# One unread float32r product in each unit of the first head's maxima

**Profile.** One profiled execution on the slowest core, in us unless ns is written; L12 is line 12 of the kernel. 1 busy time (PEld: TensorE's weight loads), 2 busy tenths in 40 slices (PEclk: granted clock), 3 DMA queues, 4 the chain that ended last, 5 costly groups with the idle time before them and its releaser, 6 DMA issues. The chain is left out here.

```text
span 933.3 us, 18760 instructions
## 1 busy us (share of the span) xinstructions
PE 816.8 (88%) x7638; PEld 608.1 (65%) x7638; DVE 644.3 (69%) x1085; ACT 511.0 (55%) x729; POOL 104.0 (11%) x102
## 2 busy tenths in 40 slices
PE   4899999999999999558759669999999999999655
PEld 3676666676766776348438537777777777776454
DVE  3667698787887878762234485888888888867331
ACT  1676786967769677512111014677667767674100
POOL 1313223132231321000001000000000000000010
PEclk9999999999999999678558855999999999999656
DMA  3286645675548554329393453889779898520000
GB/s 105 70 220 159 158 157 132 181 175 152 170 109 209 140 159 132 52 88 384 66 159 135 94 123 78 173 190 190 176 152 212 164 187 197 127 92 2 0 1 6
DMA packets 67466, 127.76 MB, mean 137 GB/s; under 512 B 10859, under 2 KB 38509, under 8 KB 66607
## 3 DMA queue, kind: packets, MB, share of 16 engines
q1 hardware_dynamic: 67380, 126.57, 55.1%
HBM read 86.97 MB, written 39.57 MB: 136 GB/s over the span
## 5 line engine op out<-in xcount | busy, mean ns | idle before, releaser
L1775 DVE TENSOR_REDUCE unit_max<-bank 128x1 f32<-128x512 f32 (+1 forms) x390 | 238.4, 655 | 42.3 <-PE bank L956 39.9
L1300 ACT ACTIVATE prob<-bank 128x1024 f32<-128x1024 f32 (+1 forms) x208 | 192.3, 973 | 88.3 <-PE bank L980 88.2
L980 PEld LDWEIGHTS bank<-q_stack,k_stack 49*128 49x128 f32 x1568 | 107.6, 196 | 16.0 <-ACT q_stack L1292 7.4
L956 PE MATMUL bank<-k_stack,q_stack 49*128 49x512 f32 (+1 forms) x416 | 106.6, 510 | 11.4 <-DVE unit_max L1771 5.7
L996 PE MATMUL bank<-prob,vals 128*32 128x128 f32 x3136 | 113.4, 283 | 1.5 <-issue 1.5
L980 PE MATMUL bank<-q_stack,k_stack 49*128 49x128 f32 x1568 | 107.6, 276 | 3.8 <-ACT q_stack L1292 3.4
L996 PEld LDWEIGHTS bank<-prob,vals 128*32 128x32 f32 x3136 | 83.8, 112 | 25.7 <-issue 22.0
L709 PE MATMUL bank<-eh,hw 128*128 128x512 f32 (+1 forms) x200 | 94.1, 595 | 2.5 <-DVE logits L1489 2.5
L680 PE MATMUL bank<-hc_high,w_high 128*128 128x512 f32 (+1 forms) x200 | 82.1, 411 | 9.8 <-ACT hc_high L1148 7.5
L1161 ACT ACTIVATE eh<-normed,hw 128x512 f32<-128x512 f32 (+1 forms) x100 | 80.1, 805 | 0.2 <-DVE normed L1479 0.2
L680 PE MATMUL bank<-hc_high,w_low 128*128 128x512 f32 (+1 forms) x200 | 79.6, 399 | 0.0
(11 more groups left out here) (307 smaller groups left out, 1163.6 us busy)
## 6 DMA issues: line engine op xcount, KB each, us to landing
k_stack<-k_scratch SPq DMA_DIRECT2D x288, 96.0 KB, 4.9
vals<-v_scratch SPq DMA_DIRECT2D x16, 833.0 KB, 5.4
v_scratch<-vst SPq DMA_DIRECT2D x12, 1088.0 KB, 11.6
hc_raw<-in_ctx_t SPq DMA_DIRECT2D x24, 512.0 KB, 4.2
k_scratch<-k_high SPq DMA_DIRECT2D x24, 512.0 KB, 5.0
k_scratch<-k_low SPq DMA_DIRECT2D x24, 512.0 KB, 5.9
k_stack<-k_scratch SPq DMA_DIRECT2D x96, 104.0 KB, 3.7
w_ffn<-in_l SPq DMA_DIRECT2D x4, 1920.0 KB, 15.6
```

Source lines behind the costliest of these rows:

```text
L956: last = nc.tensor.matmul(bank[:, at, 0:hi - lo], q_stack[half_rows[half], s, :], k_stack[s % NKB][half_rows[half], lo:hi], start=True, st ...
L980: last = nc.tensor.matmul(bank[:, at + half, t * T:(t + 1) * T], k_stack[s % NKB][half_rows[half], k * P:(k + 1) * P], q_stack[half_rows[h ...
L1300: A(prob[:, e % NPB, :, 0:width], bank[:, at:at + 2, 0:width], ACT.Exp).then_inc(c_exp, 1)
L1775: V.tensor_reduce(unit_max[:, s % 2, u, half:half + 1], bank[:, at[half], 0:width], AX_X, ALU.max, negate=True).then_inc(c_red, 1)
```

**Starting point.**

| | before |
|---|---|
| time, median of 3 | 928.24 us (925.89 to 931.89) |
| the profiled execution: its time, its span | 935.12 us, 933.3 us |
| mean granted clock of TensorE | 0.899 |
| busy over the span: TensorE, VectorE, ScalarE | 88%, 69%, 55% |
| maxima products (line 956), first and last start | 535.7 and 833.6 us |
| stretch 565 to 570 us | TensorE busy 5.00 of 5.00 us (58 products), clock 0.50 |
| stretch 590 to 595 us | TensorE busy 5.00 of 5.00 us (110 products), clock 1.00 |
| stretch 620 to 660 us | TensorE busy 39.23 of 40.00 us, VectorE 35.87, clock 1.00 |

**Task.**

```python
qp = (q @ Wq.T + bq).reshape(b, l, H, E)
kp = (k @ Wq.T + bq).reshape(b, s, H, E)
vp = (v @ Wq.T + bq).reshape(b, s, H, E)
scores = jnp.einsum('blhe,bshe->bhls', qp, kp)
attn = jax.nn.softmax(scale * scores, axis=-1)
out = jnp.einsum('bhls,bshd->blhd', attn, vp)
```

**Patch.**

`spare_product` multiplies a 128 x 128 block of `pick_high` with 512 columns of `pick_high` (both float32r, loaded earlier and unchanged here) into a whole PSUM bank. It is issued behind each of the units 2 to 15 of the maxima ahead of the loop, 14 in all, alternately into bank 6 and bank 7. It signals no semaphore and nobody reads it.

```diff
+            def spare_product(to):
+
+                nc.tensor.matmul(bank[:, to, :], pick_high[:, 0].rearrange("p f c -> p (f c)"),
+                                 pick_high[:, 0:4].rearrange("p j f c -> p (j f c)"), start=True, stop=True)
+
...
             dve_s.wait(pe, "q_first")
             for m in range(EU + LEAD):
                 maximum(m)
+                if m >= 2:
+                    spare_product(6 + m % 2)
             turn_maxima(0)
```

**Effect.** The kernel now needs 0.53% more time.

The changed kernel takes 934.4 us in the median of 11 executions (929.3 to 948.0) against 928.8 us before; the ratio is 1.0053, with an interval of 1.0029 to 1.0076. A later measurement of the same two kernels gave 933.3 against 927.6 us, ratio 1.0077 (1.0046 to 1.0109). It is slower by 0.3 to 1.1 per cent; 917 us were predicted.

What follows compares the result with a forecast made beforehand. VectorE was taken to pace the first head's maxima, TensorE at half clock the loop's beginning. 928.2 - 11.5 (loop steps at full clock, shorter latencies) + 0.5 gave about 917 us, range 913 to 930.

Steps and rivals of the forecast that it cites:

- a gain of 11 us: Loop from 555.8 us: five and a half two-unit steps at full instead of half clock, 2.0 us saved each, 11 us.
- One product more makes a unit about 1.28 us.: First head's maxima, half clock: a spare adds about 0.43 us of TensorE, making 1.28 us against the unit's 1.13 us.
- the 1.7 us of the forecast: First head's maxima: eleven units cost up to 0.15 us more each at half clock, 1.7 us; at full clock nothing.
- Three products of 512 columns fill TensorE at half clock, so the clock rises within the maxima.: First head's maxima: a spare per unit keeps TensorE full, as query products did, so full clock comes before the loop.
- At full clock it is then a little over half busy, which holds it up.: First head's maxima after the rise: TensorE busy 0.64 of 1.13 us a unit, expected to hold the full clock.
- A step takes 4.72 us at half and 2.71 us at full clock, 11 us in the loop's beginning.: Loop from 555.8 us, half clock until 583 us: two-unit steps each save 2.0 us at full clock, 11 us together.
- If it fails, only the cost is left: 930 us.: Clock doesn't rise in the maxima or falls in the pause before the loop: 930 us; within 1% had chance 0.35.
- Transfers may give back 1 or 2 us.: Loop: transfers for the later heads have 11 us less time, which may lose 1 or 2 us of the gain.

Runs made afterwards that it cites:

- 14 spare products together: Against the changed kernel: no spares within the maxima, all 14 back to back after unit 15, ahead of the first head's maxima turn; 936.0 us, ratio 1.0050 to before.

**Why the prediction was wrong.**

The forecast was a gain of 11 us to 917 us; the changed kernel took 934.4 us against 928.8 us. A unit is two maxima products of 49 rows and 512 columns, and the change puts one unread product of 128 rows and 512 columns behind each of 14 units ahead of the loop. Half clock is a granted clock of 0.50, or 1.2 GHz.

The gain failed to come because one spare product a unit does not hold TensorE's clock: in three profiles it fell to 0.50 at 536 to 538 us, soon after the first spares, and stayed there until 581 us or later. The main cause of the loss of 5 us is more time at half clock, 186.2 us against 176.0 us in the medians of 21 and 51 executions. At 0.41 us for each of them that is 4.2 of the 5.1 us. The direct cost of the spares, some 1.5 us from the first maxima product to the first scores by three profiles of each kernel, lies at half clock and is partly in these 4.2 us; counted once, it is 1.5 us, and 0.41 of the other 8.7 us gives 3.6 us (an estimate). Both go with the longer units: with spares of 49 rows, as many and with as many columns, the unit stayed at 1.13 us, and the kernel took 929.0 us with 177.1 us at half clock, although the clock stood at 0.50 through the maxima there too.

- **"One product more makes a unit about 1.28 us."** It made it 1.44 us. The term is three times 0.43 us: it took the unit's own two products as one behind the other, and forgot the weights. But the two run side by side and last 0.79 us, as long as one spare product alone. The columns thus take 0.85 us of the 1.44 us, and the rest is two weight loads of 0.29 us: a full-height product and the two 49-row products that share the array don't hide each other's. That the direct cost still came out near the 1.7 us of the forecast is luck: the first head's units took 2.3 us more, a wait for VectorE behind them took in 1.5 us of that, and the spare right ahead of the turn of the maxima added 0.6 us.
- **"Three products of 512 columns fill TensorE at half clock, so the clock rises within the maxima."** This step failed and took the forecast with it. TensorE showed busy 5.00 of 5.00 us, as in the loop at half clock, and the clock stood at 0.50 from 536 to 538 us on in all three profiles of the changed kernel. What brought the clock up within 3 to 5 us in these runs were products of one form back to back: the query products, which start every 0.21 us for 256 columns at 1.2 GHz, and 14 spare products together, up about 3 us after their start. The loop's own mix of small products took 13.6 to 36.8 us from its first scores. The Trainium skill, "TensorE: Matmul & The Clock Gate", section "Part 1: The HAM clock gate", says that sustained activity releases the throttle. The 14 products together agree with it; the busy share of the profile, over 99% in 14.4 us of the changed kernel's maxima, does not show that activity.
- **"At full clock it is then a little over half busy, which holds it up."** It did not: the changed kernel had 1.00 from 533.5 us, with spares from 534.85 us on, and fell at about 537 us. A unit took 0.86 us there, with TensorE busy all the time, and not 0.64 of 1.13 us. Two spares a unit held the clock in the one such execution that was profiled, at 919.7 us, and by their times and mean clocks in two more of ten.
- **"A step takes 4.72 us at half and 2.71 us at full clock, 11 us in the loop's beginning."** Right in mechanism and size: where two spares a unit kept the clock up, those steps took 2.7 us, and from the first scores to the last maxima product it was 266.0 us against 273.2 to 277.7 us before. The whole execution was 9 us under before.
- **"If it fails, only the cost is left: 930 us."** The fallback was too small, 934 us were measured. It took the rest of the kernel's half-clock time as fixed, and it was 10 us more. The loop's own rise moves: 18, 28 and 28 us after its first scores in profiles of before, 27, 27 and 37 us in those of the changed kernel, 13.6 us in one with only the eleven spares of the first head. So do the stages behind the last maxima product, 97.4 to 99.7 us before and 99.5 to 100.2 us in the changed kernel. Not one of 21 executions of the changed kernel had a mean clock of 0.905 or more, against 28 of 51 before.
- **"Transfers may give back 1 or 2 us."** No sign of it: with the clock up from the start, TensorE was busy 5.00 and 4.99 us in the stretches 560 to 565 and 565 to 570 us, and its thinnest stretch there, 4.49 of 5.00 us from 585 us on, stands in the kernel before too, 15 us later.

What stays open is why the kernel spends more time at half clock later on, in the loop and behind it, when the units ahead of the loop are longer. The eleven spares of the first head alone (929.5 against 927.6 us) and the three of the second head alone (931.4 against 929.0 us) each made no difference clear of the noise, so it is the two together, or the sum of two small losses. That the moment at which a later stage begins decides when it gets the clock back is only argued; no run moved it alone.

**What to carry to other kernels.**

A spare product between products of another form can cost more than its columns, as each change of form may add a weight load that nothing hides (here 0.29 us each). In the form of its neighbours it cost nothing here, but did not hold TensorE's clock either; two full-height ones together did, in one profiled execution and, by time and mean clock, in two more of ten. A busy share of 100% does not show whether it works. Read the granted clock of the stretch. As the clock falls one way or the other from execution to execution, compare the mean clocks of many executions, not two traces: here the profile of the slower kernel was the shorter one. And a few us added at half clock can come with more half-clock time elsewhere: here 1.5 us in the stage of the change went with some 3.6 us elsewhere (an estimate).

**What the runs showed of the hardware.**

- Full-height products of one form hide their weight loads at half clock (256 columns every 0.21 us, loads of 0.33 us under them), and so did the second of two spares in a row (0.67 us at full clock for both, where a single one takes 0.43 us, 534.85 to 535.28 us in the changed kernel). Between a full-height product and two 49-row ones the load was exposed, 0.72 us for 512 columns. A 49-row product on the rows of one of the two had its load under them. The Trainium skill, "TensorE: Matmul & The Clock Gate", section "Part 3: Packing small matmuls — row/col tiling", says that weight loads overlap running products only when the row group differs, and in its first part also where the load goes to the background weight buffer. The change of form agrees with the narrower sentence (0.72 us). The query products, all on the same rows, and the 49-row spare do not agree with it (0.21 us a product; a unit of 1.13 us), and the measurement decides.
- The loop is no safe place for the clock: with the 14 products together one execution fell to 0.50 at 563 us, in the loop's first steps, where TensorE had been busy 2.90 of the 4.00 us before, and again at 781.5 us for some 10 us, where it had been busy 6.49 of 7.00 us.
- With two spares a unit, the same program took 918.7 to 949.8 us in ten executions, with mean clocks of 0.927 to 0.895.
